# A third bank for attention maxima, partial products for the late projections, moved weight splits and a new order in a two-layer fused kernel

**Profiler page.** The page is one execution under the profiler, slowest core; times in us unless marked ns, Lnnn a source line. Parts: engine busy times, 40 slices in busy tenths (PEclk is TensorE's granted clock), DMA queues, the critical chain, the costliest instruction groups (busy, mean ns, idle before and its releaser), DMA issues.

```text
span 172.3 us, 3591 instructions; the slowest of 8 cores (170.4 to 172.3 us)
## 1 busy us (share of the span) xinstructions
PE 163.9 (95%) x1172; PEld 128.7 (75%) x1172; DVE 138.5 (80%) x407; ACT 99.6 (58%) x210; POOL 77.2 (45%) x98
## 2 busy tenths in 40 slices
PE   7999998999999999999999988999999999999980
PEld 6865676455645556546779987998899999999960
DVE  2366879887779789877548898879997999989984
ACT  2168757875576658787797746484544334343420
POOL 8365798998959997667000342200120380000000
PEclk9999889999999999999999999999999999999998
DMA  5899995000000000000000000000000000000100
GB/s 113 227 329 306 319 326 212 0 6 0 4 0 0 0 4 0 0 4 0 2 4 0 2 0 4 0 0 0 4 2 0 0 4 0 0 8 0 34 0 30
DMA packets 4320, 8.37 MB, mean 49 GB/s; under 512 B 823, under 2 KB 3406, under 8 KB 3918
## 3 DMA queue, kind: packets, MB, share of 16 engines
q1 hardware_dynamic: 3742, 7.89, 14.8%
q10 hardware_dynamic: 560, 0.25, 0.5%
HBM read 7.88 MB, written 0.26 MB: 47 GB/s over the span
## 4 chain that ended last, share of the span: by engine, by line
PE 79%; DVE 13%; issue 3%; POOL 2%; ACT 0%; DVEq 0%; POOLq 0%
PE bank L510 10%; PE bank L522 9%; PE bank L492 9%; PE bank L734 7%; PE bank L620 4%; PE bank L453 4%; PE bank L458 4%; PE bank L719 4%; PE bank L721 4%; PE bank L720 4%; PE bank L462 3%; PE bank L469 3%; DVE acc L1172 2%; DVE acc L1318 2%; POOL rstd L1420 2%
## 5 line engine op out<-in xcount | busy, mean ns | idle before, releaser
L1053 DVE TENSOR_REDUCE nm<-bank 128x1 f32<-128x512 f32 x64 | 42.0, 686 | 8.3 <-PE bank L492 8.1
L844 ACT ACTIVATE probs<-bank 128x512 f32<-128x512 f32 x44 | 25.1, 598 | 10.4 <-PE bank L510 10.3
L939 ACT ACTIVATE gel<-bank,vec 128x256 f32<-128x256 f32 x34 | 16.2, 475 | 25.4 <-PE bank L721 24.6
L510 PE MATMUL bank<-qx,ks 128*128 128x512 f32 x64 | 29.6, 475 | 0.0
L492 PE MATMUL bank<-ks,qm 128*128 128x512 f32 x64 | 28.9, 462 | 0.5 <-DVE nm L1053 0.5
L1418 POOL TENSOR_SCALAR rstd<-mv 128x2 f32<-128x2 f32 x6 | 1.4, 232 | 40.4 <-DVE mv L1029 40.4
L734 PE MATMUL bank<-fc,a 128*128 128x128 f32 x120 | 18.6, 278 | 0.8 <-DVE acc L1318 0.5
L1318 DVE SCALAR_TENSOR_TENSOR acc<-bank,comb_all,acc 128x128 f32<-128x128 f32 x60 | 18.1, 343 | 0.3 <-PE bank L734 0.2
L620 PE MATMUL bank<-w,hz 128*128 128x128 f32 x128 | 17.2, 279 | 0.3 <-ACT hz L897 0.3
L1300 DVE SCALAR_TENSOR_TENSOR a<-bank,vec,gel 128x256 f32<-128x256 f32 x34 | 16.3, 479 | 1.4 <-issue 1.2
L492 PEld LDWEIGHTS bank<-ks,qm 128*128 128x128 f32 x64 | 12.4, 194 | 6.5 <-DVE nm L1053 1.9
(11 more groups left out here) (244 smaller groups left out, 390.9 us busy)
## 6 DMA issues: line engine op xcount, KB each, us to landing
w<-in_w SPq DMA_DIRECT2D x2, 1024.0 KB, 10.0
fc<-in_fc SPq DMA_DIRECT2D x1, 1920.0 KB, 16.4
fc<-in_fc SPq DMA_DIRECT2D x1, 960.0 KB, 18.9
rows<-in_rows SPq DMA_DIRECT2D x1, 512.0 KB
w_dt<-in_w_dt SPq DMA_DIRECT2D x1, 256.0 KB, 4.7
sfc<-in_sfc SPq DMA_DIRECT2D x1, 256.0 KB, 10.4
out<-x_all SPq DMA_DIRECT2D x2, 128.0 KB, 2.0
w_in<-in_w_in SPq DMA_DIRECT2D x1, 192.0 KB, 4.4
```

Of the source, the lines that this page charges most:

```text
L510: pe.matmul(ps_t[j % 2][:], ks[:, g, kt * P:(kt + 1) * P], qx[:, n % 2, 2 * rp:2 * rp + 2, :], start=True, stop=True).then_inc(t_made, 1)
L844: a.activation(prob(j), ps_t[j % 2][:], ACT.Exp, scale=SCALE).then_inc(exp_done, 1)
L939: a.activation(gel[:, k % RING, :], ps_g[k % RING][:, 0:SH], ACT.Gelu, bias=bias).then_inc(gelu_done, 1)
L1053: v.tensor_reduce(nm[:, n % 2, t, r:r + 1], ps_m[i % 2][:], AX, ALU.max, negate=True).then_inc(s_read, 1)
```

**Starting point.**

- median of 3 runs: 173.21 us (172.69 to 190.5)
- profiled execution, slowest core: span: 172.3 us
- cores of that execution: 170.4 to 172.3 us
- TensorE matmul busy: 163.9 us (95%), 1172 instructions
- TensorE weight load busy: 128.7 us (75%)
- VectorE busy: 138.5 us (80%), 407 instructions
- ScalarE busy: 99.6 us (58%), 210 instructions
- GpSimd busy: 77.2 us (45%), 98 instructions
- chain that ended last: PE 79%, DVE 13%, issue 3%, POOL 2%
- HBM traffic: 47 GB/s over the span

**Task.**

```python
# per core x is [512, 128]; two layers, each x = x + s * silu(f)
xn = layernorm(x)
s = mamba_like(xn)      # in_proj, causal conv of 4 taps, sigmoid gate, state = 0.9 state + 0.1 u, out_proj, + res
f = encoder(xn)         # 16 heads of 8 channels, softmax attention; layernorm;
                        # 4 groups x 2 experts, relu, F=256; layernorm
x = x + s * silu(f)
xn = layernorm(x)
q, k, v = relu(xn @ Wq), relu(xn @ Wk), xn @ Wv     # 4 heads of 32
s = (linear attention of q, k, v) @ W_proj + b_proj
scores = softmax(xn @ gate_w.T)                     # 15 experts, top 3, weights renormalized
h = xn @ fc1[e] + b;  a = gelu(h[:, F:]) * h[:, :F] * mult[e]   # F=128
f = sum_e comb[:, e] * (a @ fc2[e] + b2[e]) + shared expert (F=256)
x = x + s * silu(f)
```

**Patch.** Six things at once:

- PSUM: the maxima get three banks in place of two. `ps_c` has no bank of its own any more and shares the one of the attention output, for layer two's small products alone. Shifts go through `ps_b`, attention turns through `ps_a`. The experts' up products alternate between `ps_a` and bank 1, the down products between `ps_b` and bank 0.
- The late query, key and value products are made of parts: three fp32r passes each. GpSimd rounds their weight and takes its rest.
- The rests of the second layer's up weights (`fc1`, `sfc1`), which VectorE took, are taken by GpSimd, over the weights themselves; ScalarE rounds all of them, `sfc1` too (GpSimd before).
- The relus of experts 0 and 1, on VectorE before, go to ScalarE.
- Eight of the ten fill products are not issued (their steps lie past the end). Each of the two left waits for all earlier uses of its bank.
- Every table of steps is new, and the second layer's units get lists of steps for each engine in place of a regular spacing.

```diff
-LAG = 16
-EARLY = 4
-SHIFT = [9, 19, 27, 32, 42, 50, 57, 67]
+SHIFT = [21, 43, 60, 84, 104, 137, 151, 185]
-OUTPUT = [27, 32, 43, 49, 58, 68, 74, 102]
-TURN = [30, 40, 46, 51, 61, 70, 80, 93]
+OUTPUT = [60, 77, 115, 132, 173, 180, 199, 214]
+TURN = [75, 115, 138, 145, 182, 190, 214, 216]
-UP = [[68, 72, 77, 91, 95, 106, 117, 126], [139, 140, 141, 144, 149, 153, 165, 176]]
-DOWN = [[76, 88, 93, 102, 109, 121, 132, 134], [140, 142, 149, 154, 165, 174, 177, 180]]
+UP = [[186, 189, 194, 197, 219, 221, 223, 226], [230, 231, 235, 237, 240, 242, 245, 246]]
+DOWN = [[211, 212, 215, 217, 222, 224, 229, 232], [238, 239, 241, 243, 244, 248, 249, 251]]
-RELU_ON_VECTOR = [0, 1]
-FFN1 = [184, 217]
-UNIT_DOWN = 5
-UNIT_ADD = 6
-END = 270
-FILL = [6, 12, 8, 8, 13, 18, 11, 13, 6, 19]
+FFN1 = {"up": [252, 253, 254, 258, ...], "gelu": [237, 238, ...], "mul": [218, 220, ...],
+        "down": [256, 257, 261, 266, ...], "add": [222, 230, 232, ...]}
+END = 338
+FILL = [341, 341, 233, 35, 341, ..., 341]
+MAXIMA = [3, 5, 7, 8, 9, 12, 13, 14, 17, 18, 19, 22, ..., 157, 158, 169, 170]
+SCORES = [28, 30, 31, 34, 36, 45, 46, 51, 52, 56, 58, ..., 203, 204, 207, 208]
...
-        ps_m, ps_t = bank[0:2], bank[2:4]
-        ps_o, ps_a, ps_b, ps_c = bank[4:8]
+        ps_m, ps_t = bank[0:3], bank[3:5]
+        ps_o, ps_a, ps_b = bank[5:8]
+        ps_c = ps_o
+        ps_up, ps_down = (ps_a, bank[1]), (ps_b, bank[0])
         ps_g = bank[2:5]
-        ps_y = bank[0:2]
+        ps_y1 = bank[0:2]
...
+        g_shift, ps_shift = gb, ps_b
+        g_turn, ps_turn = ga, ps_a
...
-            def fill():
-                pe.matmul(ps_o[:, 0:SH], xT[:, 0:P], xT[:, 0:SH], start=True, stop=True)
+            def fill(s):
+                pe.wait_ge(gb.read, gb.before(s))
+                pe.matmul(ps_b[:, 0:SH], xT[:, 0:P], xT[:, 0:SH], start=True, stop=True)
...
-                if i >= 2:
-                    pe.wait_ge(s_read, i - 1)
+                if i >= 3:
+                    pe.wait_ge(s_read, i - 2)
...
-                pe.matmul(ps_m[i % 2][:], q, k, start=True, stop=True).then_inc(s_made, 1)
+                pe.matmul(ps_m[i % 3][:], q, k, start=True, stop=True).then_inc(s_made, 1)
...
-                    pe.matmul(ps_b[:, 0:SH], w_qkv1[:, 0:P], xT1[:, h, :], start=True, stop=True).then_inc(gb.made, 1)
+                    pe.matmul(ps_b[:, 0:SH], qkv1_hi(0, P), xT1_hi[:, h, :], start=True, stop=False)
+                    pe.matmul(ps_b[:, 0:SH], qkv1_hi(0, P), xT1_lo[:, h, :], start=False, stop=False)
+                    pe.matmul(ps_b[:, 0:SH], w_qkv1_lo[:, 0:P], xT1_hi[:, h, :], start=False, stop=True).then_inc(gb.made, 1)
...
                     for t in range(TH):
-                        mm = pe.matmul(ps_b[:, 2 * P * t:2 * P * (t + 1)], xT1[:, h, t * P:(t + 1) * P], w_qkv1[:, P:3 * P],
-                                       start=True, stop=True)
+                        o, at = ps_b[:, 2 * P * t:2 * P * (t + 1)], slice(t * P, (t + 1) * P)
+                        pe.matmul(o, xT1_hi[:, h, at], qkv1_hi(P, 3 * P), start=True, stop=False)
+                        pe.matmul(o, xT1_hi[:, h, at], w_qkv1_lo[:, P:3 * P], start=False, stop=False)
+                        mm = pe.matmul(o, xT1_lo[:, h, at], qkv1_hi(P, 3 * P), start=False, stop=True)
...
# ScalarE
+                if s == PARTS_HI[0]:
+                    a.copy(stack_a[:, 0, :], sfc1[:]).then_inc(fc1_rounded, 1)
+                for i in range((E1 + 1) // 2):
+                    if s == PARTS_HI[i + 1]:
+                        a.copy(fc1_pair_hi(i), fc1_pair(fc1, i)).then_inc(fc1_rounded, 1)
...
# VectorE
-                if s in PARTS_LO:
-                    i = PARTS_LO.index(s)
...
-                    v.tensor_tensor(lo, w, hi.bitcast(F32), ALU.subtract).then_inc(fc1_split, 1)
-                if moe0_at(HIDDEN, s) and E0 * moe0_at(HIDDEN, s)[0] + moe0_at(HIDDEN, s)[1] in RELU_ON_VECTOR:
-                    expert(*moe0_at(HIDDEN, s))
...
# GpSimd
-            def shared_hi():
-                p.tensor_copy(stack_a[:, 0, :], sfc1[:]).then_inc(sfc1_hi, 1)
+            def shared_parts():
+                p.tensor_tensor(stack_a[:, 1, :], sfc1[:], stack_a[:, 0, :].bitcast(F32), ALU.subtract).then_inc(fc1_split, 1)
+            def qkv1_parts():
+                p.tensor_copy(qkv1_hi(0, 3 * P), w_qkv1[:]).then_inc(qkv1_split, 1)
+                pool.wait_ge(qkv1_split, 1)
+                p.tensor_tensor(w_qkv1_lo[:], w_qkv1[:], qkv1_hi(0, 3 * P).bitcast(F32), ALU.subtract).then_inc(qkv1_split, 1)
+            def fc1_parts(i):
+                pool.wait_ge(fc1_rounded, i + 2)
+                p.tensor_tensor(fc1_pair(fc1_lo, i), fc1_pair(fc1, i), fc1_pair_hi(i).bitcast(F32), ALU.subtract).then_inc(fc1_split, 1)
```

More of the change, by code:

```diff
@@ L64 @@
[L64 to L68, removed]
@@ new lines @@
+LIN_AT = [{"q": 260, "q_sb": 257, "kv": 255, "kv_sb": 240}, {"q": 308, "q_sb": 286, "kv": 289, "kv_sb": 258}]
+LIN2_AT = [{"vk": 293, "vk_sb": 266, "num": 297, "on": 270, "oT": 301, "oT_sb": 286, "pr": 304, "s1": 280}, {"vk":
+           341, "vk_sb": 341, "num": 317, "on": 295, "oT": 333, "oT_sb": 301, "pr": 335, "s1": 314}]
+FFN1 = {"up": [252, 253, 254, 258, 259, 262, 264, 268, 269, 271, 272, 274, 276, 280, 282, 284, 285, 290, 295, 298,
+        300, 302, 306, 307, 310, 313, 316, 318, 320, 322, 324, 326, 328, 331], "gelu": [237, 238, 239, 241, 243, 244,
+        246, 247, 248, 249, 250, 251, 252, 254, 255, 256, 257, 259, 283, 284, 285, 287, 288, 289, 291, 292, 293, 294,
+        295, 296, 297, 298, 299, 300], "mul": [218, 220, 225, 227, 229, 234, 235, 238, 239, 243, 247, 249, 251, 252,
+        254, 258, 259, 263, 269, 274, 276, 278, 285, 287, 289, 293, 297, 299, 300, 302, 305, 307, 309, 312], "down":
+        [256, 257, 261, 266, 267, 270, 273, 275, 277, 279, 281, 283, 286, 287, 291, 292, 294, 296, 299, 303, 305, 311,
+        314, 315, 319, 321, 323, 325, 327, 329, 330, 332, 334, 336], "add": [222, 230, 232, 236, 240, 242, 244, 246,
+        248, 250, 253, 255, 260, 262, 264, 265, 267, 268, 272, 284, 288, 290, 294, 296, 298, 301, 303, 304, 306, 308,
+        310, 311, 313, 315]}
@@ L105, with __init__ @@
+W1_HI = [123, 124, 165, 174]
+POOL_AT = {"heads0": 1, "heads1": 4, "heads2": 7, "shifted0": 8, "heads3": 10, "shifted1": 13, "shifted2": 18,
[8 rows of a table added]
+POOL_END = 338
 class Uses:
-    def __init__(self, made, read, names):
+    def __init__(self, made, read, uses):
         self.made, self.read = made, read
-        self.at = {n: i for i, n in enumerate(names)}
+        self.at = {n: i for i, (_, n) in enumerate(uses)}
+        self.steps = [s for s, _ in uses]
     def start(self, name):
@@ L116, in full, with before @@
         return self.at[name] + 1
+    def before(self, step):
+        return sum(s < step for s in self.steps)
 class Steps:
@@ L127, in after, with in_order, ga_uses, odd_uses @@
         return self.at[name] + 1
[L130 to L134, removed]
+def in_order(at):
+    return [(s, n) for s, _, n in sorted((s, i, n) for i, (s, n) in enumerate(at))]
+def ga_uses():
+    at = [(-2, "xT_0"), (-1, "k0")] + [(AT[n], n) for n in ("k1", "k2", "k3", "z0", "z1", "p", "res", "s_turn")]
+    at += [(TURN[n], f"ot{n}") for n in range(NI)]
+    return in_order(at + [(UP[h][e], f"up{h * E0 + e}") for h in range(H) for e in range(0, E0, 2)])
+def odd_uses(steps, name):
+    return in_order([(steps[h][e], f"{name}{h * E0 + e}") for h in range(H) for e in range(1, E0, 2)])
+def gb_uses():
+    at = [(-1, "xT_1")] + [(AT[n], n) for n in ("q0", "q1", "q2", "q3")]
+    at.append((AT["bo"], "bo"))
+    at += [(SHIFT[n], f"shift{n}") for n in range(NI)]
+    for h in range(H):
+        at += [(POST_AT[h][n], f"{n}_{h}") for n in ("onT", "proj", "turn2", "logits", "cturn", "bias")]
+    at += [(DOWN[h][e], f"y{h * E0 + e}") for h in range(H) for e in range(0, E0, 2)]
+    for h in range(H):
+        at += [(LIN_AT[h]["q"], f"lq_{h}"), (LIN_AT[h]["kv"], f"lkv_{h}")]
+    at.append((LIN2_AT[0]["vk"], "vk"))
+    return in_order(at + [(LIN2_AT[h][n], f"{n}_{h}") for h in range(H) for n in ("num", "pr")])
 def gc_uses():
-    at = [(0, "bo")]
-    for n in range(NI):
-        at += [(SHIFT[n], f"shift{n}"), (TURN[n], f"ot{n}")]
+    at = []
     for h in range(H):
[L143 to L146, removed]
+        at += [(TAIL_AT[h]["turn4"], f"turn4_{h}"), (TAIL_AT[h]["logits1"], f"logits1_{h}")]
+        at += [(GATE1_AT[h]["cturn1"], f"cT1_{h}"), (GATE1_AT[h]["bias1"], f"bias1_{h}")]
+    return in_order(at + [(LIN2_AT[h]["oT"], f"loT_{h}") for h in range(H)])
 VEC = [("bq", NG), ("bk", NG), ("mbq", NG), ("mbk", NG), ("mq", 1), ("mk", 1), ("conv_w", 8), ("conv_b", 2), ("dt_b", 2),
@@ L192, in build @@
         w2 = sb("w2", [P, E0, 2, P])
-        w_qkv1 = sb("w_qkv1", [P, 3 * P])
+        with nc.sbuf_tensor("w_qkv1", [P, 3 * P], F32) as w_qkv1:
+            pass
+        w_qkv1_lo = sb("w_qkv1_lo", [P, 3 * P], F32R)
         w_proj1 = sb("w_proj1", [P, P])
```

(153 more changed lines are left out.)

181 lines of the change are left out of this document (100 added, 81 removed), and 26 rows, old and new, of tables (AT, POOL_AT, TAIL_AT).

**Estimate beforehand.** TensorE was taken to bound the kernel, with VectorE the second limit. Fills 3.4 plus late products 0.7 gave 4.1 us; plus 2 for bank and order, less 1 for remaining waits: 173.2 - 5, about 168.0 us, range 163.0 to 173.0.

**After the run.** The kernel now needs 1.4% more time.

The changed kernel takes 175.54 us (median of 4 runs, 174.97 to 189.69), the kernel before beside it 172.99 us (172.69 to 190.5). The ratio is 1.0142, with a 95% interval of 1.0119 to 1.0165: slower by 1.4%, within the 2% band, where 168.0 us was forecast. One execution of each kernel took about 190 us, with the cores of one die at a lower clock; such executions are left out of the comparisons. The profiled execution took 174.97 us; its slowest core has a span of 173.2 us. In the three that are compared the slowest cores have spans of 173.2, 173.8 and 173.7 us, the medians of the eight cores are 171.3, 172.0 and 171.9 us. So the slowest core, which sets the metric, lies about 1.9 us over the typical core.

What follows compares the result with a forecast made beforehand.

Steps and rivals of the forecast that it cites:

- TensorE bounds the attention stretch, 25.00 of 25 us busy: Attention stretch from 45 to 70 us: TensorE, busy 25.00 of 25 us, bounds the kernel, though part is padding.
- Eight fills are 3.4 us of TensorE's work on the path: Fill products that feed nothing: eight of ten removed at 0.43 us each takes 3.4 us from TensorE's path.
- The late products from parts save 0.7 us: Late query, key and value products: three parts cost 0.36 us against 0.48 each in full; six products save 0.7 us.
- VectorE loses eight rests, GpSimd has idle time for them: VectorE sheds eight rests of some 0.7 us, 5.5 us in all; GpSimd takes them in idle time late in the span.
- The third bank and the finer order close part of 8.1 us of waits, worth 2 us: VectorE's waits for scores before the maxima: a third bank and finer order shorten part of 8.1 us, adding 2 us.
- The strongest way to the other side: handovers on shared banks: Shared small banks: TensorE waiting 0.3 us at 25 handovers gives 177 us; chance of slower by over 2% was 0.12.

**Why the prediction was wrong.**

The kernel got slower by 1.4% because its new order puts two waits for weight loads early into engines that work in order. ScalarE rounds the shared expert's weight before the last of four loads lands (31.5 to 32.6 us on the six cores that wait), and VectorE scales the state weights before theirs (13.8 to 15.0 us on the same six). Without both waits the kernel takes 1.0001 (0.9984 to 1.0018) times the kernel before, in place of 1.0142. The cores differ in how such a wait hits them, and the slowest sets the time: its span is 173.2 to 173.8 us in the changed kernel, where the median core has 171.3 to 172.0. It is 172.7 us (median) with the first wait alone gone, 171.3 with both, and 171.0 in the kernel before, run beside the last.

Two things make such a core slow. One is the stall itself. With the first wait gone and GpSimd's rests moved later, a core whose load landed at 16.0 us had no start on TensorE for 2.35 us, kept its full clock, and took 172.3 us, where six others took 169.6 to 170.1. Part of that gap is a two-column scaling on VectorE behind the wait, which took 1.28 us beside a GpSimd subtraction and takes 0.17 alone. The other is the clock: on the slowest core of the changed kernel it falls to 0.50, 1.2 GHz, for 3.4 us. About 1.4 us of that core's 1.8 us over a core with nearly the same wait are the clock's, an estimate. The half-clock stretch is seen in the profiled execution alone; the two others that are compared have two and three cores with the same marks, a mean clock of 0.985 to 0.988 and a span of 173.5 to 173.8 us.

In the Trainium skill, "TensorE: Matmul & The Clock Gate", Part 1 (the HAM clock gate) says that the clock is gated by how busy TensorE has been, with 1.2 GHz as the idle level. With that the trace agrees: 0.50 at 35.2 us behind 1.99 us without a start, and, with the first wait gone, at 18.9 us behind 2.36 us. Not every core with such a gap fell, as the one with 2.35 us shows.

Point by point:

- *TensorE bounds the attention stretch, 25.00 of 25 us busy.* This is where the reading failed first. Busy time of matmuls has their latency in it. Eight fills of 0.43 us were taken out of the old order, and on undisturbed cores the last write did not come earlier (168.1 to 168.4 us with ten, 168.2 to 168.7 with two). A stretch at 100% busy had room for them all.
- *Eight fills are 3.4 us of TensorE's work on the path.* This term carried the sum, and it was wrong: taken from the kernel before alone they are worth 0.7 us (ratio 0.9959). That fits the stretches at a clock of 0.81 that no longer occur: three executions with ten fills in which the die concerned kept a mean clock of 0.99 and more took 173.0 to 173.4 us, as with two. That a fill's row stands in the chain of waits didn't make it cost time: TensorE was the last to end there, but the end did not move without the fill.
- *The late products from parts save 0.7 us.* Three parts start 0.12 us apart in the trace after, 0.36 us in all, as was reckoned; what that is worth in the end was not measured alone.
- *VectorE loses eight rests, GpSimd has idle time for them.* GpSimd has the time, but the rests are not free there: they stretch VectorE's operations that run beside them. Two z products took 2.20 us (0.59 before), two gate steps of eight elements 1.02 and 1.22 us (0.28 and 0.17 before). The Trainium skill's page "SBUF — State Buffer", section "Who interferes with whom", says that the two engines share a port pair, as an exclusive lock. The trace agrees: each of the four stretched operations ends within 0.1 us of the end of a GpSimd rest. Moving the rests behind 87 us, with both waits gone, took 0.65 us off the median core.
- *The third bank and the finer order close part of 8.1 us of waits, worth 2 us.* VectorE's wait for scores fell to 6.7 us on the slowest core, and from 7.1 to 6.0 us between cores with a full clock. On undisturbed cores the 48th maximum ended 2.0 us earlier (55.7 against 57.7 us), so the lead was real. It was given back before the 64th (74.9 against 74.0 us), which the new order puts behind the residual, the statistics, the scan and the stretched z products. With waits and stretches gone the 64th comes at 73.3 us, yet the last exp ends at 86.7 us, as before (86.6). What in the order of TensorE between those two takes the rest was not tried and stays open.
- *The strongest way to the other side: handovers on shared banks.* It named the right side and the wrong mechanism. With both load waits gone nothing is left of the loss, so what shared banks cost is no more than the other parts bring; their price was not measured alone.
- *What was not in the sum:* the position of waits for loads in the new order, and that the metric takes the slowest of eight cores. The scaling of the state weights goes from step 23 to step 6 in the step tables, and its load lands at 12.0 to 16.1 us, by core, in the kernel before.

**What to carry to other kernels.**

When a new order moves the first use of a loaded weight, look up when the load lands and what stands behind the wait in that engine's order; one semaphore counted over four loads makes the first user wait for the last. What such a wait costs differs by core, with when the load lands, what another engine is doing and whether the clock falls behind the gap. Here one core of eight at least was hit in each of the three executions compared: set the slowest beside the median core before explaining the kernel. Filler products in the chain of waits are not savings: try them out alone, as the chain names what ran last, not what would be missed.

**What the runs showed of the hardware.**

- The half-clock stretches lasted 3.4 us each: at 35.2 us on one core of the changed kernel, and with the first wait gone at 18.9 us on one core, or at 18.2 us with GpSimd's rests moved later as well. They came behind 1.99, 2.36 and 2.37 us without a start on TensorE. Of two cores with gaps of 2.35 and 1.71 us neither fell.
- A third level of the granted clock, 0.81, shows for 2.6 to 15.1 us between 15 and 33 us, two neighbouring cores at a time. With ten fills in the old order four cores of one die had it, with ten in the new order six of eight. With two fills it was none in the old order, and none to two cores in the new one. It depends on the chip too: on the second chip the kernel before, with its ten fills, has mean clocks of 0.99 to 1.00 on every core.
- What 0.81 costs differs: 7.7 to 10.3 us of it go with spans of 171.7 to 172.3 us in the kernel before, against 170.4 to 170.6 without. With two fills in the new order a core with 15.1 us of it took 170.9 us, where the others of full clock took 170.0 to 171.1.
- A VectorE operation on eight elements per partition takes 0.17 or 0.28 us alone and 1.0 to 1.2 us beside a GpSimd subtraction of 1.28 us.
